# Two transformer layers on one core: weight splits moved earlier, a top-8 search in the router, tail tiles with their own memory, and the second layer's projections placed among attention heads

**Profiler page.** How to read it: one execution, slowest core, us unless ns; L and a number is a source line. 1 busy time by engine, 2 the same in 40 slices (tenths; PEclk the granted TensorE clock), 3 DMA queues, 4 the chain that set the end, 5 groups by cost and what they waited for, 6 DMA issues and landing times.

```text
span 714.4 us, 11291 instructions
## 1 busy us (share of the span) xinstructions
PE 634.8 (89%) x3982; PEld 517.0 (72%) x3991; DVE 391.8 (55%) x753; ACT 302.3 (42%) x448; POOL 145.1 (20%) x147
## 2 busy tenths in 40 slices
PE   4988899887799999999968788879998899999985
PEld 3777767676588888888857465645676778888864
DVE  6378245767425454555435757995348643344535
ACT  4466453451323333334321445437755543333421
POOL 5411032442202222222210000000213431222210
PEclk9999999899779999999999969999999999999988
DMA  8344586120001111111100030222211201111101
GB/s 324 115 157 176 146 187 144 50 67 23 22 1 45 46 59 49 44 44 44 44 23 0 1 121 1 81 90 71 86 54 53 67 23 45 45 44 45 44 0 60
DMA packets 27204, 49.00 MB, mean 69 GB/s; under 512 B 4672, under 2 KB 9184, under 8 KB 27168
## 3 DMA queue, kind: packets, MB, share of 16 engines
q1 hardware_dynamic: 26848, 48.38, 22.5%
q10 hardware_dynamic: 320, 0.13, 0.1%
HBM read 36.57 MB, written 11.93 MB: 68 GB/s over the span
## 4 chain that ended last, share of the span: by engine, by line
issue 40%; PE 28%; DVE 17%; POOL 6%; ACT 4%; DMA 2%; SPq 2%; DVEq 1%; POOLq 0%; ACTq 0%
PE PS L514 6%; POOL wqkv_hi L478 4%; DVE nmx L1435 3%; PE PS L796 3%; PE PS L781 3%; PE PS L754 3%; DVE x L1498 2%; DMA qk_slot<-k_scr 2%; PE PS L898 2%; PE PS L657 2%; PE PS L659 2%; DVE stats L1334 2%; PE PS L670 1%; PE PS L579 1%; SPq L339 1%
## 5 line engine op out<-in xcount | busy, mean ns | idle before, releaser
L1179 ACT ACTIVATE qk_hi<-xn 128x512 fp32r<-128x512 f32 x82 | 51.7, 631 | 176.9 <-DVE xn L1641 144.1
L514 PE MATMUL PS<-h_hi,wqkv_lo 128*128 128x512 f32 x304 | 106.8, 408 | 11.9 <-POOL wqkv_lo L478 7.2
L514 PE MATMUL PS<-h_hi,wqkv_hi 128*128 128x512 f32 x304 | 105.2, 404 | 1.9 <-DVE h_lo L1368 1.1
L1638 DVE TENSOR_TENSOR pr<-pr,PS 128x512 f32<-128x512 f32 x60 | 41.2, 687 | 108.3 <-PE PS L514 98.8
L514 PEld LDWEIGHTS PS<-h_hi,wqkv_lo 128*128 128x128 f32 x304 | 59.3, 195 | 26.5 <-POOL wqkv_lo L478 7.6
L1643 DVE TENSOR_TENSOR qk_lo<-xn,qk_hi 128x512 fp32r<-128x512 f32 x70 | 48.4, 692 | 50.6 <-ACT qk_hi L1179 50.6
L1175 ACT ACTIVATE pr<-PS 128x512 f32<-128x512 f32 x82 | 48.7, 594 | 60.1 <-PE PS L514 60.1
L514 PEld LDWEIGHTS PS<-h_hi,wqkv_hi 128*128 128x128 f32 x304 | 58.7, 193 | 14.8 <-DVE h_lo L1368 1.5
L514 PE MATMUL PS<-h_lo,wqkv_hi 128*128 128x512 f32 x160 | 64.2, 402 | 0.0
L478 POOL TENSOR_TENSOR wqkv_lo<-fw_raw,wqkv_lo 128x768 fp32r<-128x768 f32 x18 | 33.1, 1837 | 128.3 <-ACT wqkv_lo L1157 128.3
L514 PE MATMUL PS<-h_lo,wqkv_lo 128*128 128x512 f32 x144 | 58.0, 403 | 0.0
(11 more groups left out here) (239 smaller groups left out, 1354.4 us busy)
## 6 DMA issues: line engine op xcount, KB each, us to landing
fw_raw<-in_ffn SPq DMA_DIRECT2D x41, 384.0 KB, 3.0
qk_slot<-q_scr SPq DMA_DIRECT2D x64, 132.0 KB
q_scr<-qk_hi SPq DMA_DIRECT2D x16, 256.0 KB
q_scr<-qk_lo SPq DMA_DIRECT2D x16, 256.0 KB
qk_slot<-k_scr SPq DMA_DIRECT2D x64, 64.0 KB
wmod<-in_wmod SPq DMA_DIRECT2D x1, 1536.0 KB, 12.5
x<-in_x SPq DMA_DIRECT2D x2, 512.0 KB, 4.1
wmod<-in_wmod SPq DMA_DIRECT2D x1, 1024.0 KB, 9.2
```

The source lines that it names most:

```text
L514: ins = nc.tensor.matmul(dst, left(a, c), right(b, c), start=n == 0, stop=n == total - 1)
L1179: nc.scalar.activation(hidR[b][0], hid[b], ACT.Copy).then_inc(f["hi"], 1)
L1638: tt(hid[buf] if half is None else gu[buf], gact[buf], PS[:, 5, :], ALU.mult).then_inc(f["gu"], 1)
```

**Starting point.**

- median of 3 runs: 717.28 us (712.46 to 720.55)
- profiled execution: 716.13 us, span 714.4 us
- PE busy: 634.8 us (89%)
- DVE / ACT / POOL busy: 391.8 / 302.3 / 145.1 us
- mean granted TensorE clock: 0.955 of full speed
- granted clock, 170 to 190 us (router of layer 0): 0.83
- granted clock, 360 to 380 us (last tiles of layer 0): 0.83
- granted clock, 420 to 440 us (first causal heads): 0.80
- granted clock, 700 to 714 us (end): 0.78

**Computes.**

```python
for l in (0, 1):
    sa, ca, ga, sb, cb, gb = split(silu(c[l]) @ wmod[l], 6)
    h = layernorm(x) * (1 + ca) + sa
    x = x + signed_gate(ga) * attention[l](h)   # l=0: window of 64, l=1: causal, one k/v head
    h = layernorm(x) * (1 + cb) + sb
    x = x + signed_gate(gb) * ffn[l](h)
# ffn[0]: softmax router, 16 experts in 4 groups: best 2 groups by their maximum,
#         then top 4 experts; inner size 176; shared expert 352
# ffn[1]: sigmoid router, 8 experts, top 2; inner size 128; shared expert 1024
# every expert: (silu(h @ W1.T) * (h @ W3.T)) @ W2.T, weighted by the router
```

**Patch.** In five parts:

- Feed-forward tiles 0, 1 and 2 of each layer are loaded and split among the heads of the layer's values pass, instead of after it.
- The router of layer 0 takes the top 4 of 16 by `max` and `max_index` (eight largest per row) instead of comparing all pairs; a dummy `Silu` follows the router's `Exp` or `Sigmoid`; batch 0's logits are moved ahead of the first `down`.
- All tail tiles but the first have memory of their own (`fwE`), and ScalarE splits the first of them in the last loop iteration.
- VectorE's output steps of batch 0 are placed between parts of the tail units ("staggered"), batch 1's come before `h_low(2, 0)`, and batch 1's normalise goes from ScalarE to VectorE.
- In layer 1 the first batch's second query half and all projections of batch 1 are put among the 16 heads of batch 0; batch 1 gets its own `q1R` memory, and the gates go between heads of batch 1.

The core of the diff:

```diff
+        q1R = [qkR, [w[:, :, :].rearrange("p k n -> p (k n)").rearrange("p (m t) -> p m t", t=S) for w in wqkv]]
...
-            if isinstance(i, int) and (2 <= i < 4 or i == TILES[0] - 1):
-                return fwE[i % 2]
-            return fwR[s]
+        def apart(l, i):
+
+            return isinstance(i, int) and (2 <= i < 4 or i > TILES[l] - TAIL[l])
+
+        def weights(l, i, s):
+
+            return fwE[i % 2] if apart(l, i) else fwR[s]
...
             def causal_maxima():
+                later = {1: (0, 1), 3: (1, 2), 5: (1, 0), 7: (1, 1), 9: (1, 3)}
+                project1(0, 2)
+                pe.wait_ge(y_gated, 2 * B * 2)
+                project1(0, 3)
+                project1(0, 0)
+                filler(6, 3)
+                norm_transposes(2, (1,))
+                filler(6, 3)
+                pe.wait_ge(qhi, 4 * B + 2)
+                for i in range(H):
...
+                    scores(1, i // SLOTS, i % SLOTS, 0)
+                    if i in later:
+                        project1(*later[i])
...
+                for s in range(SLOTS):
+                    scores(1, BQ, s, 1)
+                    if s % 2:
+                        gates(1, (s // 2,))
...
-            for m in range(4):
-                project1(0, m)
-                if m == 2:
-                    norm_transposes(2, (1,))
-            maxima_pass(1, ([[]] + [next1(*ms) for ms in ((0,), (1,), (2, 3))], [[]] * SLOTS))
+            causal_maxima()
...
                 for u in range(UNITS):
                     exponentials(l, u)
+                    if u in (2 * SLOTS - 1, 3 * SLOTS - 1, 7 * SLOTS - 2):
+                        i = u // SLOTS - 1 if u < 4 * SLOTS else 2
+                        weights_high(l, i // 2, i % 2)
...
-                chosen = ranks(masked[:, :, :], 4, E, tri, lambda i: early_product(0, 4) if i == 2 else None)
-                then(tt(masked[:, :, :], prob[:, :, :], chosen, ALU.mult))
+                for t in range(T):
+                    ins = nc.vector.max(top[:, t, :], masked[:, t, :])
+                then(ins)
+                for t in range(T):
+                    ins = nc.vector.max_index(topi[:, t, :], top[:, t, :], masked[:, t, :])
+                then(ins)
+                early_product(0, 3)
+                then(nc.vector.tensor_copy(top[:, :, 0:4], topi[:, :, 0:4]))
+                hits = cmpA[:, :, :, 0:4]
+                shape = [P, T, E, 4]
+                then(tt(hits, iota[:, :].unsqueeze(1).unsqueeze(3).to_broadcast(shape),
+                        top[:, :, 0:4].unsqueeze(2).to_broadcast(shape), ALU.is_equal))
+                then(nc.vector.tensor_reduce(rank[:, :, :], hits, X, ALU.add))
+                then(tt(masked[:, :, :], prob[:, :, :], rank[:, :, :], ALU.mult))
                 combine_parts(masked[:, :, :], E)
-                early_product(0, 5)
+                for u in range(4, EU):
+                    early_product(0, u)
...
-                for k, (u, b, i) in enumerate(units):
-                    if k == TAIL[l] + 1:
-                        out_of_ffn(0)
-                    if l == 0 and k == len(units) - 1:
+                last_unit(n, 0)
+                aggregate = half_out(0, 0)
+                last_unit(n, 1)
+                if aggregate:
+                    aggregate()
+                aggregate = half_out(0, 1)
+                if aggregate:
+                    aggregate()
+                for k in range(n + 1, 2 * n):
+                    last_unit(k, 0)
+                    if l == 0 and k == n + 1:
                         norm_scales(2, slice(0, 1))
-                    unit(u, u % 2, b, (i - SHT[l]) % HALVES[l])
+                    last_unit(k, 1)
+                first = half_out(1, 0)
+                last = half_out(1, 1)
                 if l == 0:
+                    first()
+                    last()
                     h_low(2, 0)
-                out_of_ffn(1)
-                if l == 0:
                     norm_scales(2, slice(1, B))
+                    normalise(2, 1)
```

More of the change, by code:

```diff
@@ L314, in _, with load_ffn, load_ffn_rest @@
                 load(name, w_flat[:, 0:w, :], io[name].rearrange("k p n -> p k n"))
+            def load_ffn(l, p, s, i):
+                if not (isinstance(p, int) and p == 0):
+                    sp.wait_ge(ff[l]["split"], 2 * p + s - 1)
+                sp.dma_start(fw[s][:, :], io[f"ffn{l}"][bass.ds(i, 1), :, :].rearrange("a p n -> (a p) n"))\
+                    .then_inc(ff[l][f"w{s}"], 16)
+            def load_ffn_rest(l):
+                with sp.Fori(2, TILES[l] // 2) as p:
+                    for s in range(2):
+                        load_ffn(l, p, s, 2 * p + s)
+                if TILES[l] % 2:
+                    load_ffn(l, TILES[l] // 2, 0, TILES[l] - 1)
             for b in range(B):
+                if b:
+                    for s in range(2):
+                        load_ffn(0, 0, s, s)
                 for i, m in enumerate(ORDER0[b]):
@@ L353, in _ @@
             load_attention(0)
[L355 to L371, removed]
+            load_ffn_rest(0)
             for b in range(B):
@@ L387, in _ @@
                                  k1_scr[b, :, :, :].rearrange("l r t -> (l r) t")).then_inc(k1_loaded, 16)
+            sp.wait_ge(ff[0]["split"], TILES[0])
+            for s in range(2):
+                load_ffn(1, 0, s, s)
             store_maxima(sp, 1, 0)
@@ L494, in _ @@
                         weights_low(l, EARLY, EARLY % 2)
-                with pool.Fori(2, TILES[l] // 2) as p:
+                with pool.Fori(2, LOOPS[l]) as p:
                     for s in range(2):
                         weights_low(l, 2 * p + s, s)
-                if TILES[l] % 2:
-                    weights_low(l, TILES[l] - 1, (TILES[l] - 1) % 2)
+                for i in range(2 * LOOPS[l], TILES[l]):
+                    weights_low(l, i, i % 2)
         @block.tensor
@@ L546, in shifts1, with gates @@
                 ins.then_inc(mod_ps, 1)
-            def gates(l):
+            def gates(l, which=(0, 1)):
                 pe.wait_ge(scb_done, l + 1)
@@ L553, in gates @@
                     pe.wait_ge(v_taken, 2 * B)
-                for g in range(2):
+                for g in which:
                     for b in range(B):
@@ L560, in gates @@
                                                    wmod[l][:, k, col:col + D], start=k == 0, stop=k == KC - 1)
-                ins.then_inc(mod_ps, 1)
+                if 1 in which:
+                    ins.then_inc(mod_ps, 1)
             def norm_transposes(n, batches=range(B)):
@@ L616, in project1 @@
                     pe.wait_ge(hl_ready, 2 * (4 + b) + 2)
[L617 to L621, removed]
+                    pe.wait_ge(split, 2)
+                if m >= 2:
+                    pe.wait_ge(loaded["wkv1"], 16)
+                    pe.wait_ge(h_ready[b], 2 * 2 + 2)
+                if (b, m) == (0, 1):
+                    pe.wait_ge(h_ready[1], 2 * 2 + 2)
+                elif b and m != 1:
+                    pe.wait_ge(qF_ready, {2: 3, 0: 3, 3: 5}[m])
+                elif b:
+                    pe.wait_ge(qF_ready, 4)
                 bank = BANKS1[b][m]
@@ L694, in max_rows, with local_maxima @@
                     .then_inc(a["mt"], 1)
-            def maxima_pass(l, beside):
+            def local_maxima(beside):
                 pe.wait_ge(consts, CONSTS)
-                if l == 0:
[L700 to L703, removed]
+                pe.wait_ge(qlo, 4)
                 for b in range(B):
-                    if b and l == 0:
+                    if b:
                         pe.wait_ge(v_taken, 2)
                         filler(8, 4)
[L709 to L713, removed]
+                    pe.wait_ge(qhi, (4, 6)[b])
                     for s in range(SLOTS):
-                        scores(l, BQ * b, s, b)
+                        scores(0, BQ * b, s, b)
                         for work in beside[b][s]:
@@ L718, in maxima_pass, with causal_maxima @@
                     if b:
[L719 to L723, removed]
+                        max_rows(0, 0)
+                        pe.wait_ge(qhi, 4 * B)
                     with pe.Fori(BQ * b + 1, BQ * (b + 1)) as g:
                         for s in range(SLOTS):
[L726 to L729, removed]
+                            scores(0, g, s, b)
+                max_rows(0, 1)
+            def causal_maxima():
+                later = {1: (0, 1), 3: (1, 2), 5: (1, 0), 7: (1, 1), 9: (1, 3)}
[8 more added lines that the diff above has]
+                for i in range(H):
+                    if i == 1:
+                        pe.wait_ge(v1_taken, 1)
+                    elif i == 8:
+                        pe.wait_ge(qhi, 4 * B + 3)
+                    scores(1, i // SLOTS, i % SLOTS, 0)
+                    if i in later:
+                        project1(*later[i])
+                pe.wait_ge(qhi, 4 * B + 6)
+                pe.wait_ge(v1_taken, 2)
```

(97 more changed lines are left out.)

169 lines of the change are left out of this document (88 added, 81 removed).

**Forecast.** TensorE, busy 634.8 of 714.4 us, was taken as the bound, so only its waits and the low clock after them could be gained: 15 + 7 + 8 + 0 to 2, about 31 us, giving 686 us, range 676 to 698.

**Effect.** Change in run time: -4.7%.

The changed kernel takes 683.02 us (median of 4 runs, 679.22 to 684.82) where the kernel before takes 715.63 us in the same comparison: ratio 0.9532, 95% interval 0.9458 to 0.9605.

What follows compares the result with a forecast made beforehand.

Steps and rivals of the forecast that it cites:

- Tail tiles: Last feed-forward tiles: own memory gets splits done in time, removing 10.7 us of TensorE waits and about 5 of clock, 15 in all.
- Router 0: Layer 0's router: search replaces some 12 us of VectorE passes by about 5; wait, half clock and table-load delay go: 7 us.
- Layer 1's start and heads: Layer 1: shorter 4.41 us wait and less before the first head, about 4 us; projections filling gaps and spread gates, about 4 more.
- the step for the heads: Layer 1's heads: projections fill TensorE gaps of 0.4 us per head, 3.67 us of gates spread over VectorE-bound heads: about 4 us.
- Early splits: Values passes: splits among the heads remove no TensorE wait; slower exponentials there may take 1 or 2 us back.
- Shorter end and second layer's table load: Staggered output steps at the end and layer 1's table load: perhaps 2 us gained together.

**Why the prediction was right, and where it was not.**

The forecast was 686 us (676 to 698), and 683.02 us was measured. The main cause is the memory of the tail tiles: before, TensorE waited three times, 3.79, 3.43 and 3.43 us, for a split that could begin only once its buffer had been read, and ran at a granted clock of 0.79, 0.75 and 0.63 over the 7 us behind each wait. About half of the gain comes from there.

- **Tail tiles, forecast 15 us: right, in its waits and in its clock.** With this part taken out of the changed kernel, it took 700.04 us instead of 683.02, 17.0 us more; put alone into the kernel before, it made 714.30 us into 699.37, 14.9 us less. The three waits come and go with it. The clock's share was put at 5 us. In the two feed-forward stretches TensorE was busy 4.4 us longer with the waits back in the changed kernel, and 7.2 us less with them gone from the kernel before.
- **Router 0, forecast 7 us: right.** This was the wait for the product behind the comparison, the half clock after it and 0.7 us behind a table load. With the all-pairs comparison put back, the kernel took 691.93 us, 8.9 us more, and TensorE waited 4.43 us again for the product behind it; the stretch that holds the router was 6.1 us longer. The wait of 0.74 us behind a table load, which the kernel before had, did not come back with it. The forecast took the new search for about 5 us of VectorE. It took 2 us for the eight rows' values and indices, and two passes over 512 elements 1.4 us.
- **Layer 1's start and heads, forecast 4 and 4 us: the start came out, the step for the heads did not.** The first causal head came 4.4 us earlier after batch 0's transposes. From there to the last maxima 1.9 us went and not 4, so the stage gave 6.3 us and not 8. The 4 us were to come from projections in TensorE's gaps and from gates spread over heads that VectorE bounds. The 16 heads of batch 0 did take 29.9 us instead of 34.0, with one projection more among them. But they had run at a granted clock of 0.86, and 0.50 over the first 6 us, and now ran at 1.00; TensorE was busy 3.8 us less in them and idle about as long as before. So most of those 4.1 us are clock. VectorE, busy 26.4 of 34.0 us in these heads before, is now busy nearly throughout (27.4 of the first 28.3 us), and so bounds them. Batch 1's heads with the gates took longer: 425.26 to 458.70 is 33.4 us where 452.18 to 483.40 was 31.2, at a granted clock of 0.90 instead of 1.00. The step that failed is thus the gain from filling gaps and spreading the gates.
- **What was shown of the projections, and what was not.** With the projections ahead of the heads, on all three engines, the 16 heads took 25.8 us, but the start was 10.0 us later and the kernel took 692.12 us. So standing among the heads is worth having. That does not measure the change, since the kernel before had four of its projections among the heads already. What kept the clock up at the start of layer 1 was not separated either: the shorter wait, and twelve filler matmuls that the changed kernel puts on both sides of batch 1's transposes, came together.
- **Early splits, forecast to remove no wait and to cost 1 or 2 us through ScalarE: the cost was real, its mechanism was wrong.** Layer 0's values pass became 4.7 us longer, because a load of weights that had to wait for a split held up the keys behind it in the one issue queue, TensorE waited 2.74 us, and the clock was 0.63 over the next 7 us. With the loads of tiles 2 and 3 and the split of tile 2 moved behind the pass, and the other two splits left in it, the pass took 53.0 us. With all early splits undone it took 53.4 us, and the kernel 679.23 us at a ratio of 0.9527 against 0.9532: no difference that can be measured.
- **Shorter end and second layer's table load, forecast perhaps 2 us.** With the tail memory taken out and the rest of the change left in, layer 1 from its combine transposes to the end took 128.0 us where the kernel before took 129.2. The stretch ahead of it, with layer 1's router, went from 41.8 to 40.4 us. That makes 1.2 and 1.4 us in single traces.
- **A term that the sum did not have.** Between batch 0's transposes and the combine transposes of layer 0, 52.4 us became 40.2. With the comparison put back they are 46.3, so 6.1 of the 12.2 us have another source than the search. TensorE is busy 42.9 us of the stretch before, 38.5 with the comparison put back and 37.0 in the changed kernel. So 4.4 of those 6.1 us are clock, and 0.7 is the wait behind the table load. The kernel before entered this stretch at a low clock, the changed one did not. The two windows, before and then after (length, busy us and instructions of PE, PEld, DVE, ACT, POOL, the granted clock, DMA share, GB/s):

```profile
131.70:140.00 8.30, 7.90 (x64) 6.42 (x66) 6.00 (x13) 5.23 (x7) 2.67 (x4) 0.64 0.00 0
```

```profile
136.70:145.00 8.30, 7.34 (x79) 6.28 (x80) 8.02 (x12) 3.77 (x5) 5.26 (x5) 1.00 0.13 46
```

A clock of 0.64 for 8.3 us is worth 0.36 x 8.3 = 3 us, by estimate. What keeps the clock up there in the changed kernel was not separated. This gain and the 4.7 us lost just ahead of it nearly cancel, and a sum that had neither came out close: that part of the agreement is luck.

After the wait of 3.43 us near the end of the kernel before, the granted clock was 0.63 over 7.2 us of matmuls and 1.00 over the 7 us that followed; in the changed kernel, without the wait, it was 1.00 from the same tile's first matmul on. The Trainium skill, TensorE: Matmul & The Clock Gate, section "What's actually happening", says that the slow state is the default and that activity lifts it. The trace agrees in these stretches. A low clock also came without a long wait: it was 0.57 from 425 to 429 us in the changed kernel, behind waits of at most 1.02 us, and no run shows why.

In layer 0's values pass the hold-up was in the issuing and not in the DMA engines: the load of the next queries was issued at 108.00 us and that of their keys at 108.43, and the engines had run dry at 107.6. The Trainium skill, DMA: Bandwidth & Descriptors, section "Queues, rings and completion order", says that each DMA engine takes its descriptors in ring order. No run here shows that step apart from the order in which the loads were issued.

**What to carry to other kernels.**

Where a ring of two buffers runs out of work to hide behind, at the last tiles, look for memory that is dead by then and split the last tiles into it early: three waits of 3.4 to 3.8 us were worth 15 to 17 us, since the clock fell after each. Before moving a load to an earlier place in an issue queue, ask what it waits for and what stands behind it there. A projection costs least among operations that another engine bounds: here five projections delayed the heads by 10.0 us when they stood ahead, and lengthened them by 4.1 us when they stood among them. Before a shorter stretch is put down to a better order, compare the granted clock of the two: the 16 heads that lost 4.1 us had run at 0.86 before and ran at 1.00 after.

**What the runs showed that was not expected.**

- A load that had to wait in the issue queue kept the whole core's DMA waiting: nothing was issued for 2.1 us and 0 GB/s moved in three slices of 0.3 us, in a stretch of 12 us that moved 186 GB/s on average. The pass took 58.1 instead of 53.3 us.
- The eight-largest search is cheap on narrow rows: 0.71 us for eight rows of 16 elements, and 0.17 us with 0.07 us of loading for each index search, against 2.3 to 3.4 us for one pass over 2048 elements.
- Two stretches at a low clock, close to each other, came and went apart. The kernel before ran at 0.64 over the first 8.3 us of layer 0's feed-forward, and the changed one at 0.63 over 7 us inside the values pass. With the early loads and splits undone in the changed kernel neither was there: the values pass took 53.4 us and the clock behind it was 1.00. So the one in the pass came with the loads. Why the other went stays open: the wait ahead of it was 3.03 us before and 2.79 us in the changed kernel.
